# Twelve filler multiplications on TensorE and four small copies on ScalarE placed behind a branch, ahead of the second layer

## The diff under test

TensorE gets twelve multiplications of the 128x128 tile of ones into bank 1: six ahead of its wait for `counted`, four ahead of the wait for `rooted`, two ahead of the wait for `xn_made`. ScalarE gets four copies of a column of ones into a new tile of four columns, ahead of the root. Nothing reads either result.

```diff
     def tensor_program(pe):
+
+        keep_warm(nc, banks[:, 1], k["ones"], 6)
         pe.wait_ge(norm.counted, TT)
+        keep_warm(nc, banks[:, 1], k["ones"], 4)
         pe.wait_ge(norm.rooted, 1)
+        keep_warm(nc, banks[:, 1], k["ones"], 2)
         pe.wait_ge(xn_made, 1)
...
     def scalar_program(act):
+        for n in range(4):
+            nc.scalar.activation(k["idle"][:, n:n + 1], k["ones"][:, 0:1], ACT.Copy)
         norm.act(act)
...
-        mark = sb("mark", [P, 1])
+        mark, k["idle"] = sb("mark", [P, 1]), sb("idle", [P, 4])[:]
```

## What the kernel has to compute

```python
x = L0_attn_x                                   # (4, 256, 256)
xn = _layernorm(x, axis=-1)
x = x + _L0_attn_ref(xn, ...) + _L0_ffn_ref(xn, ...)   # state-space mixer; attention and 8 experts
xn = _layernorm(x, axis=-1)                     # the chain of the norm meant here
x = x + _L1_attn_ref(xn, ...) + _L1_ffn_ref(xn, ...)   # state-space mixer; 16 experts
return x
```

```python
m = jnp.mean(x, axis=axis, keepdims=True)
v = jnp.var(x, axis=axis, keepdims=True)
xn = (x - m) / jnp.sqrt(v + eps)
proj = hidden_states @ in_proj_w * _mup_vector()   # hidden_states is xn
```

## Baseline

| what | us |
|---|---|
| time, median of 3 runs (lowest, highest) | 292.8 (292.6, 292.92) |
| time of the profiled execution | 291.74 |
| its span, by core | 287.5 to 289.8 |
| TensorE busy (core 1) | 92% of the span |
| mean granted clock by core | 0.974 to 0.984 |

### One profiled run, no edit

The page is one execution under the profiler, slowest core; times in us unless marked ns, Lnnn a source line. Parts: engine busy times, 40 slices in busy tenths (PEclk is TensorE's granted clock), DMA queues, the critical chain, the costliest instruction groups (busy, mean ns, idle before and its releaser), DMA issues.

```text
span 289.3 us, 5298 instructions; the slowest of 8 cores (287.5 to 289.8 us)
## 1 busy us (share of the span) xinstructions
PE 266.4 (92%) x2014; PEld 165.4 (57%) x2014; DVE 134.2 (46%) x365; ACT 131.7 (46%) x359; POOL 3.5 (1%) x15
## 2 busy tenths in 40 slices
PE   8898999999999989999999999999619979999993
PEld 8755676767766774534343434345306747558772
DVE  2235465564645785721701741241333797930131
ACT  2445756657566877433223321221407678233140
POOL 0000000000000000000000200000000000000000
PEclk9999999999999999999999999999955999999999
DMA  7999999300000027368989867999992240000000
GB/s 191 311 266 319 331 341 324 118 0 2 1 0 2 1 46 220 117 212 268 336 243 323 303 191 267 279 320 327 341 333 84 50 100 0 0 3 2 1 0 18
DMA packets 13654, 47.68 MB, mean 165 GB/s; under 512 B 1320, under 2 KB 6712, under 8 KB 12344
## 3 DMA queue, kind: packets, MB, share of 16 engines
q1 hardware_dynamic: 13192, 45.99, 49.6%
q10 hardware_dynamic: 432, 1.29, 1.8%
HBM read 47.11 MB, written 0.17 MB: 163 GB/s over the span
## 4 chain that ended last, share of the span: by engine, by line
PE 84%; DVE 9%; issue 3%; ACT 2%; DVEq 0%; ACTq 0%
PE banks L1009 14%; PE banks L1035 7%; PE banks L498 5%; PE banks L506 5%; PE banks L82 4%; PE banks L1830 4%; PE banks L517 3%; PE banks L1811 3%; PE banks L549 3%; PE banks L1814 3%; PE banks L1020 3%; PE banks L88 3%; PE banks L521 2%; PE banks L529 2%; DVE l_conv_x L457 1%
## 5 line engine op out<-in xcount | busy, mean ns | idle before, releaser
L1009 PE MATMUL banks<-k_raw,l_kv 128*32 128x512 f32 x384 | 45.7, 596 | 0.0
L1075 ACT ACTIVATE x_x_r<-banks 128x256 f32<-128x256 f32 x24 | 9.2, 385 | 54.1 <-PE banks L1009 54.1
L1100 DVE TENSOR_TENSOR x_x_g<-x_x_r,banks 128x256 f32<-128x256 f32 x24 | 10.1, 420 | 50.5 <-ACT x_x_r L1075 50.5
L564 ACT ACTIVATE at_probs<-banks,at_nb 128x256 f32<-128x256 f32 (+1 forms) x64 | 26.0, 424 | 0.0
L1035 PE MATMUL banks<-k_raw,x_x_g_t 128*32 128x256 f32 x384 | 25.5, 385 | 0.0
L1009 PEld LDWEIGHTS banks<-k_raw,l_kv 128*32 128x32 f32 x384 | 11.0, 109 | 20.0 <-issue 18.3
L498 PE MATMUL banks<-at_hn_t,at_weights 128*128 128x256 f32 x64 | 16.6, 381 | 1.2 <-DVE at_pt_b L600 1.2
L506 PE MATMUL banks<-at_weights,at_o 128*128 128x256 f32 x64 | 16.4, 381 | 0.0
L594 DVE TENSOR_SCALAR at_probs<-at_probs,at_ri 128x256 f32<-128x256 f32 (+1 forms) x64 | 16.1, 316 | 0.6
L1020 PEld LDWEIGHTS banks<-k_small,x_x_g 128*128 128x128 f32 x48 | 4.8, 140 | 19.7 <-issue 18.4
L578 ACT ACTIVATE at_o<-banks 128x256 f32<-128x256 f32 x16 | 6.2, 385 | 21.7 <-PE banks L550 21.7
(11 more groups left out here) (337 smaller groups left out, 488.9 us busy)
## 6 DMA issues: line engine op xcount, KB each, us to landing
k_raw<-in_x_w SPq DMA_DIRECT2D x32, 768.0 KB, 6.9
k_raw<-in_x_w SPq DMA_DIRECT2D x7, 1088.0 KB, 11.9
at_weights<-in_wq_tiles SPq DMA_DIRECT2D x4, 512.0 KB, 11.9
at_weights<-in_wo_tiles SPq DMA_DIRECT2D x4, 512.0 KB, 12.2
k_in_raw<-in_in_w SPq DMA_DIRECT2D x1, 1344.0 KB, 6.1
k_in_raw<-in_in_w SPq DMA_DIRECT2D x1, 1160.0 KB, 11.6
hi_x_raw<-in_x_w SPq DMA_DIRECT2D x1, 1088.0 KB, 14.0
hi_s_delta<-in_delta SPq DMA_DIRECT2D x1, 1024.0 KB, 9.8
```

What stands on the lines that cost most here:

```text
L564: op = self.nc.scalar.activation(self.probs[:, u % 2, dst], self.ps_s[:, u % 2, h, src], ACT.Exp, bias=self.nb[:, u % 2, n:n + 1], accum_o ...
L1009: mm = self.nc.tensor.matmul(self.ps_uv[u % 2][rows, :], self.buf["x"][:, c, first:first + Q1], self.raw(s)[:, c * 2 * FS0:(c + 1) * 2 * FS0],
```

## Forecast, written ahead of the run

It took the chain from the norm to layer 1's first product as the bound, with TensorE's last wait on slow cores being for code. Terms +2.7 - 1.0 = +1.7 us gave 294.5 us, range 292.3 to 295.7.

## Timing with the edit

Change in run time: +0.7%.

| | before | after |
|---|---|---|
| time, median us (lowest, highest) | 292.7 (292.38, 292.92) | 294.74 (294.54, 294.87) |
| profiled execution, us | 291.74 | 294.82 |
| spans of its cores, us | 287.5 to 289.8 | 290.2 to 293.0 |

The ratio is 1.007, with a 95% interval of 1.0052 to 1.0087: slower, by 2.0 us. Three executions of kernels further down (322.57 us with the copies only, 334.13 with thin loads and the change, 341.18 with 24 fillers) had a lower granted clock on cores of one die, and the ratios leave them out.

The account below looks back on a forecast made before the run.

Parts of the forecast that it names:

- The fillers would not run in the gap but behind it: TensorE before layer 1's first product: fillers start only when the transposes could, at 216.76 us on core 1.
- TensorE has no code until then: Core 1, behind the 7.27 us branch record: TensorE's code arrives only about 216.7 us, after the tokens at 215.5.
- Twelve fillers cost 12 x 0.22 = 2.7 us: TensorE ahead of the transposes, half clock: 2.7 us all on core 1's path, some 2 us where code comes earlier.
- 0.7 to 1.2 us come back with the clock: Layer 1's first products: the clock rises sooner relative to them, giving back 0.7 to 1.2 us.
- The sum +1.7 us: Whole kernel: filler cost +2.7 us less 1.0 us of returned clock makes it 1.7 us slower; chance of slower 0.72.
- The copies hide beneath the fillers: ScalarE ahead of the norm's root: four copies delay the root by perhaps 0.5 us, hidden beneath the fillers.
- The other side: TensorE's code there shortly after 210 us, fillers fill the gap at full clock: 0.5 + 2 us back, 290.3 us; faster 0.18.

## Afterwards

### Why the prediction was right in its time and wrong in two of its terms

The main cause: on TensorE the fillers run ahead of the transposes of the normalized tokens, on the path that sets the end, and push them 4.84 us back, on the mean of the 8 cores, counted from the start of the norm's statistics. The earlier full clock gives back 2.10 us, and 2.75 us reach the end of the span. The fillers start no earlier than the transposes did, because TensorE's code behind layer 0's last branch comes some 7 us after the branch. The median time went from 292.7 to 294.74 us. With the fillers alone, without ScalarE's copies, the kernel took 294.66 us; with the copies alone 293.11.

**The fillers would not run in the gap but behind it: right.** TensorE's branch lasts 7.03 us before and 6.97 after, and the first filler, which waits for nothing, starts 4.55 us into the norm, where the first transpose had started at 4.75; the tokens are done at 4.57. By core it came from 1.05 us ahead of the tokens' end to 0.77 us behind it. On core 1:

```profile
216.74 5.18 PE L88 MATMUL banks<-k_ones 128*128 128x128 f32 x24 [6.67 <-issue]
```

**The reason given, that TensorE has no code until then: right, and what delays the code was found.** When the seven loads of layer 1's expert weights beside the branch were cut to 16 columns, the DMA engines' share fell from 1.00 to 0.03 on core 1, the branch from 7.03 to 3.57 us on the mean of the cores, and the time to 290.16 us. A packet of 16 KB in an instruction queue, which in the changed kernel starts 2.4 to 2.6 us ahead of the first filler (2.5 to 3.0 with the loads thin), started 4.5 us after the branch with them and 1.0 us without. But that the transposes' last wait is for code on the slow cores held on four of the eight cores only; on the others, the slow cores 4 and 7 among them, they followed the tokens within 0.21 us, and the tokens were late because ScalarE's root was. The Trainium skill, page "Runtime: NRT & Kernel Launch", section "Instruction fetch mechanics", says: "A taken branch whose target isn't in the current 2-page window forces a DMA fetch of the target page before execution can continue". This case agrees, with the time that the branch lasted: 3.6 us with nearly idle DMA engines, 7.0 with full ones. The Trainium skill, page "DMA: Bandwidth & Descriptors", section "Queues, rings and completion order", has each DMA engine take its queues in turn packet by packet; that the code's packet came at 210 to 211 us instead of 214 to 215 on core 1 once the loads were gone fits it, but no run here shows the turns themselves.

**Twelve fillers cost 12 x 0.22 = 2.7 us: wrong, this term was mis-sized by half.** The 0.22 us were right, at the half clock. But they were taken from the transposes, where one call is one matrix instruction, while a multiplication of this type is two. The row above has x24 for twelve fillers; the kernel before already had 26 fillers at its start, recorded as 52 instructions. It is 24 x 0.22 = 5.3 us, and the measured shift 4.84: the first filler starts 0.2 us ahead of where the transposes stood, and on core 1 the last fillers already ran at the full clock. The Trainium skill, page "FP8 and Floating Point Precision", section "TensorE Precision Notes", counts four passes for true FP32. An estimate by it, 12 x 4 passes x 128 columns at one column per cycle and 1.2 GHz, is 5.1 us; the row's 5.18 us agree.

**0.7 to 1.2 us come back with the clock: wrong, too small.** Between the transposes and the turn of the decay exponents (L1561), from where on both kernels run alike, it was 2.10 us on the mean of the cores (10.67 to 8.57). On core 1 the transposes gained 0.49 us and the twelve matrix instructions behind them 2.44 us. I had counted part of the chain of the time steps as ScalarE's and VectorE's, which gain nothing; but on core 1 ScalarE had waited for TensorE inside it, and TensorE reached L1561 late behind its own slow products.

**The sum +1.7 us: that it came out near the measured +2.0 is in part luck.** Both wrong terms were too small, the cost by 2.1 us and the gain by 1.1 us, and they have opposite signs. By the traces the sum is +4.84 - 2.10 = +2.74. The profiled execution before, at 291.74 us, was 1 us below its median, the one after at its median; over all executions the cores' spans, from the first to the last instruction, grew by 2.4 us. The rest of the way to 2.0 lies outside the spans, and no run explains it.

**The copies hide beneath the fillers: right.** The fillers alone cost as much as both. Alone, the copies put 0.38 us before the norm's root on core 1, because ScalarE's code is late as well, and the time was 293.11 us, ratio 1.0024 (1.0007 to 1.0041).

**The other side, that the code is there early and the fillers fill the gap at full clock: it did not come, and code some 3.3 us earlier did not make it pay.** With the loads thin the fillers start at 1.23 us into the norm, but the clock falls all the same: on core 1 it is 0.50 when they start at 212.65, and on cores 3 and 4 it falls only after they have started. They end behind the tokens, and the kernel with the change was still 1.0 us slower than the one without, 291.16 to 290.16 us. Code that is there as soon as TensorE's last product ends was not tried.

**The number of fillers is no way out either, as far as was tried.** Six cost 2.73 us at the transposes and gave back 0.72, for 294.53 us; 24 cost 8.17 and gave back 2.19, for 297.95 us. With 24, the fillers on three cores stood still for 0.8 to 1.5 us in between, seemingly for code again.

### What to carry to other kernels

Before putting filler work behind a branch, find when the first instruction there that waits for nothing could start; if the branch's own record lasts as long as the gap, fillers cannot run in it and stand in front of the real work. Price a filler in matrix instructions of its data type at the clock that it will find, not in calls, and compare it with what the products behind it can win: here 5 us of fillers against 2.9 us on core 1. A gap behind a branch in which the DMA engines are full is worth a look at the loads first: thinning them gave 2.45 us (292.61 to 290.16), as a bound and not as a usable kernel.

### What the runs showed of the hardware that was not expected

The code behind a taken branch reached TensorE 7.0 us after the branch with full DMA engines and 3.6 us after it with nearly idle ones, on the mean of the cores. The difference lies ahead of the code's packet, which started 4.5 us and 1.0 us after the branch; from its start to the first filler it was 2.4 to 2.6 us in the changed kernel and 2.5 to 3.0 with its loads thin. ScalarE had a like delay: on core 1 the four copies, which wait for nothing, came 6.52 us after its last work with full DMA engines and 2.31 us after it with nearly idle ones. VectorE did not: on core 1, with the DMA engines as full, its statistics started 0.63 us after its last instruction ahead of its own branch. Why it was spared stays open.

The granted clock did not come back at one time behind the first filler. With six fillers it was back by the first products on three cores and only behind them on five, though all eight had the same instructions. The three had spans of 289.2 to 289.6 us and the five 290.9 to 293.7, and the time is that of the slowest: what pays on some cores only does not show in it.
